# Splitting the experts' weights and summing their squares inside the attention steps, and loading the pieces back at the head of the z stage

## The diff under test

In `attend`, each of the 16 steps handles half an expert (step 4b + hg takes matrix hg % 2 of expert 2b + hg // 2). SP loads the matrix as fp32, GpSimd makes the high part and the low part, SP stores both to a DRAM tensor `w_d` (the store waits for the low part). In layer 0, ScalarE squares the matrix in four pieces between its exponentials, GpSimd adds the squares within each partition by halving, TensorE adds over the partitions in a new item "sum" of the plan in the following step, and VectorE copies the sums into `s1` or `s2`. At the head of `moe_input`, SP issues 16 loads that bring all parts back to SBUF, ahead of the z stores. In layer 0 the store of part of x to DRAM moves there too. `moe_weights` is gone. The scales' square root, maximum, reciprocal and product stand at the head of `moe_tiles`, over all experts at once. To make room in SBUF, the tables of `moe_route` are built in 8 chunks with two buffers instead of 4 chunks with all buffers. The diff, cut to its core:

```diff
@@ resident
+        self.w_d = [nc.dram_tensor(f"w_d{i}", (EXPERTS, 2, P, 4 * h), F16, kind="Internal").ap() for i, h in enumerate((1024, 512))]
@@ attend
+            W = 2 * self.H
+            wst = sb("wst", [P, 2, W])
+            wpt = sb("wpt", [P, 2, 2 * W], F16)
+            wsq = sb("wsq", [P, 2, W]) if layer == 0 else None
...
+            sum_at = (3, 0) if layer == 0 else None
...
+                if (g, a) == sum_at:
+                    plan.append(("sum",))
...
-            ring = [n for n, item in enumerate(plan) if item[0] in ("max", "nmT", "oT")]
+            ring = [n for n, item in enumerate(plan) if item[0] in ("max", "nmT", "oT", "sum")]
...
+            def pe_sum(pe, slot, s, hg):
+                par = hg % 2
+                pe.wait_ge(w_acc, s + 1)
+                if par == 0:
+                    for m in range(self.NH):
+                        mm = nc.tensor.matmul(pmx[:, slot, 0, m:m + 1], wsq[:, par, m * P:(m + 1) * P], w_ones[:, 0:1], start=True, stop=True, skip_group_check=True)
+                else:
+                    mm = nc.tensor.matmul(pmx[:, slot, 0, 0:D], w_ones[:, :], wsq[:, par, 0:D], start=True, stop=True)
+                mm.then_inc(w_sum, 1)
+
+            def dve_sum(dve, slot, b, hg):
+                dve.wait_ge(w_sum, SETS * b + hg + 1)
+                e = bass.ds(2 * b + hg // 2, 1)
+                dst, n = (self.s1[:, e, :], self.NH) if hg % 2 == 0 else (self.s2[:, e, :], D)
+                nc.vector.tensor_copy(dst.rearrange("p a n -> p (a n)"), pmx[:, slot, 0, 0:n]).then_inc(w_kept, 1)
@@ act_step, after the exponential u
+                    if layer == 0 and u in (3, 5, 7, 9):
+                        i = (u - 3) // 2
+                        if i == 0:
+                            act.wait_ge(w_in[hg % 2], (32 * b + 16 * (hg // 2)) + 16)
+                            if used(s - 1):
+                                act.wait_ge(w_sum, s - 1)
+                        piece = slice(i * W // 4, (i + 1) * W // 4)
+                        nc.scalar.activation(wsq[:, hg % 2, piece], wst[:, hg % 2, piece], ACT.Square).then_inc(w_sq, 1)
@@ attend, gpsimd
+                    def step(b, hg):
+                        s = SETS * b + hg
...
+                        pool.wait_ge(w_in[par], 32 * b + 16 * (hg // 2) + 16)
+                        if hg >= 2 or used(b):
+                            pool.wait_ge(w_out[par], 32 * b + 16 * (hg // 2))
+                        nc.gpsimd.tensor_copy(hi, src).then_inc(w_hi, 1)
+                        pool.wait_ge(w_hi, s + 1)
+                        nc.gpsimd.tensor_tensor(lo, src, hi, ALU.subtract).then_inc(w_lo, 1)
+                        if layer == 0:
+                            pool.wait_ge(w_sq, 4 * s + 4)
+                            n, k = W // 2, 0
+                            while n >= (self.H if par == 0 else D):
...
+                                nc.gpsimd.tensor_tensor(wsq[:, par, 0:n], wsq[:, par, 0:n], wsq[:, par, n:2 * n], ALU.add).then_inc(w_acc if last else w_ch, 1)
+                                n, k = n // 2, k + 1
@@ attend, sync: step(b, hg, last)
+                        if used(s):
+                            store_w(*((b, hg - 1) if hg else (b - 1, SETS - 1)))
+                        if not last or hg < SETS - 1:
+                            if layer == 0 and used(s):
+                                sp.wait_ge(w_sq, 4 * s)
+                            load_w(*((b, hg + 1) if hg < SETS - 1 else (b + 1, 0)))
                         if not last or hg == 0:
                             if used(s):
                                 sp.wait_ge(pv_done, NX * s)
@@ moe
-                self.moe_weights(layer)
@@ moe_input, sync, before the z stores
+                    for e in range(EXPERTS):
+                        for w, dst in enumerate((self.w1, self.w2)):
+                            sp.dma_start(dst[:, e, :, :, :].rearrange("p c w n -> p (c w n)"), self.w_d[layer][e, w, :, :]).then_inc(self.w_in, 16)
+                    if not twice:
+                        sp.dma_start(self.x_d.rearrange("(t p) d -> p t d", p=P), self.x[:, 0:EXPERTS, :]).then_inc(x_out, 16)
                     run(sp, slot)
@@ moe_route
-            N2, CH = 2 * TILES, 4
+            N2, CH = 2 * TILES, 8
...
+                        if c >= 2:
+                            dve.wait_ge(val1, c - 1)
+                            dve.wait_ge(val2, c - 1)
+                        tt(colh[:, c % 2, :, :], over_i(NC, XC), over_n(rc[:, 1, :], c, XC), ALU.is_equal).then_inc(col_set, 1)
+                        if c >= 2:
+                            dve.wait_ge(inv_ch, c - 1)
+                        tt(rowh[:, c % 2, :, :], over_i(NC, P), over_n(rc[:, 0, :], c, P), ALU.is_equal).then_inc(row_set, 1)
@@ moe_tiles, sync
+                    if layer == 0:
+                        sp.dma_start(g1[:, :, :], d["L0_g1c"]).then_inc(g_in, 16)
+                        sp.dma_start(b2[:, :, :], over_rows(d["L0_ffn_w2_g"])).then_inc(g_in, 16)
+                        sp.wait_ge(scaled, 2)
                     sp.dma_start(b2[:, :, :], ...).then_inc(b2_in, 16)
@@ moe_tiles, tensor and scalar
+                    pe.wait_ge(self.w_in, 16 * 2 * EXPERTS)
+                        nc.scalar.activation(self.s1[:, :, :], self.s1[:, :, :], ACT.Sqrt).then_inc(root, 1)
+                        nc.scalar.activation(self.s2[:, :, :], self.s2[:, :, :], ACT.Sqrt).then_inc(root, 1)
@@ moe_tiles, vector
-                    dve.wait_ge(b2_in, 16)
+                    if layer == 0:
+                        dve.wait_ge(g_in, 32)
+                        for i, (sc, g) in enumerate(((self.s1, g1), (self.s2, b2))):
+                            dve.wait_ge(root, i + 1)
+                            nc.vector.tensor_scalar(sc[:, :, :], sc[:, :, :], 1e-12, None, ALU.max).then_inc(scale_ch, 1)
...
+                            nc.vector.reciprocal(sc[:, :, :], sc[:, :, :]).then_inc(scale_ch, 1)
...
+                            nc.vector.tensor_tensor(sc[:, :, :], sc[:, :, :], g[:, :, :], ALU.mult).then_inc(scaled, 1)
                     turned(0, 0)
                     turned(1, 1)
                     tile(0, 0)
+                    dve.wait_ge(b2_in, 16)
```

More of the change, by code:

```diff
@@ L120, in build @@
                 self.project(layer)
[L121 to L125, removed]
+                self.H = (1024, 512)[layer]
+                self.NH = self.H // P
+                with ExitStack() as kept:
+                    if layer == 0:
+                        self.s1 = self.sb(kept, "s1", [P, EXPERTS, self.NH])
+                        self.s2 = self.sb(kept, "s2", [P, EXPERTS, D])
+                    with ExitStack() as hold:
+                        self.attn = self.sb(hold, f"attn{layer}", [P, TILES, D])
+                        self.attend(layer)
+                        self.out_project(layer)
+                    self.moe(layer)
     def resident(self, ctx):
@@ L641, in attend @@
             nm_mid = sem("nm_mid")
+            W = 2 * self.H
+            wst = sb("wst", [P, 2, W])
+            wpt = sb("wpt", [P, 2, 2 * W], F16)
+            wsq = sb("wsq", [P, 2, W]) if layer == 0 else None
+            w_ones = sb("w_ones", [P, P]) if layer == 0 else None
+            w_in, w_out = [sem("w_in0"), sem("w_in1")], [sem("w_out0"), sem("w_out1")]
+            w_set, w_hi, w_lo, w_sq, w_ch, w_acc, w_sum, w_kept = (sem(n) for n in ("w_set", "w_hi", "w_lo", "w_sq", "w_ch", "w_acc", "w_sum", "w_kept"))
             maxu = self.max_units(layer)
@@ L732, in runs @@
             def runs(item, hg, first, last):
-                if first and hg == 0 and (item == ("oT", 1) or item[0] == "pv" and item[3]):
+                if first and hg == 0 and (item in (("oT", 1), ("sum",)) or item[0] == "pv" and item[3]):
                     return False
@@ L745, in slot_free @@
                     pe.wait_ge(nmT_read, s + 2)
+                elif item[0] == "sum":
+                    pe.wait_ge(w_kept, s)
                 else:
@@ L928, in _ @@
                         step(B - 1, hg, True)
+                    store_w(B - 1, SETS - 1)
+                    for par in range(2):
+                        sp.wait_ge(w_out[par], 16 * STEPS // 2)
                 @block.tensor
@@ L944, in _ @@
                     pe.wait_ge(ones_in, 16 * 2 * SETS)
+                    if layer == 0:
+                        pe.wait_ge(w_set, 1)
                     def turn(b, first, last):
@@ L962, in turn @@
                                     pe_nmT(pe, slot, s + 1)
+                                elif item[0] == "sum":
+                                    pe_sum(pe, slot, s - 1, (hg - 1) % SETS)
                                 else:
@@ L976, in _ @@
                     pe_oT(pe, 0, STEPS - 1, 1)
+                    if layer == 0:
+                        pe_sum(pe, 1, STEPS - 1, SETS - 1)
                 @block.vector
@@ L1000, in turn @@
                                     dve_nm(dve, slot, s + 1)
```

(9 more changed lines are left out.)

202 lines of the change are left out of this document (46 added, 156 removed).

## The program it belongs to

```python
def _wn(v, g):
    n = jnp.sqrt(jnp.sum(v * v, axis=-1, keepdims=True))
    return v / jnp.maximum(n, EPS) * g[:, None]
for i in range(E):
    mask = jnp.any(top_idx == i, axis=1).astype(xf.dtype)[:, None]
    xm = xf * mask
    W1 = _wn(w1_v[i], w1_g[i])
    h = xm @ W1.T + b1[i]
    h = h * jax.nn.sigmoid(h)
    W2 = _wn(w2_v[i], w2_g[i])
    out = out + mask * (h @ W2.T + b2[i])
```

## Where the time went without the edit

| What | Value |
|---|---|
| Median of 3 runs | 2462.68 us (2458.42 to 2467.80) |
| The profiled execution, its own time | 2462.16 us |
| Its span | 2460.3 us, 53785 instructions |
| Mean granted TensorE clock | 0.845 |
| Busy: TensorE matmuls, VectorE, ScalarE, GpSimd | 74%, 64%, 46%, 25% of the span |
| Moved by DMA | 196.79 MB, 80 GB/s on average |

### Profiler output for the unedited kernel

One profiled execution on the slowest core, in us unless ns is written; L12 is line 12 of the kernel. 1 busy time (PEld: TensorE's weight loads), 2 busy tenths in 40 slices (PEclk: granted clock), 3 DMA queues, 4 the chain that ended last, 5 costly groups with the idle time before them and its releaser, 6 DMA issues. The chain is left out here.

```text
span 2460.3 us, 53785 instructions
## 1 busy us (share of the span) xinstructions
PE 1823.6 (74%) x17980; PEld 1306.3 (53%) x17981; DVE 1570.8 (64%) x2726; ACT 1123.6 (46%) x2192; POOL 608.6 (25%) x518
## 2 busy tenths in 40 slices
PE   4994989843688999999159689989887142199990
PEld 2773555643577999899135234433335132177770
DVE  3653777577355566566359589989865797355554
ACT  2662555442553434444035267767784441233332
POOL 0442000023003333333326500000000233155654
PEclk8996999955668999999579789999999555599995
DMA  4324332010531111111423421211100111422226
GB/s 138 115 108 137 100 100 78 16 61 29 203 105 61 50 46 49 47 47 43 154 81 147 154 58 46 65 48 46 46 3 16 48 42 38 146 75 80 80 75 219
DMA packets 160130, 196.79 MB, mean 80 GB/s; under 512 B 23188, under 2 KB 122676, under 8 KB 159460
## 3 DMA queue, kind: packets, MB, share of 16 engines
q1 hardware_dynamic: 144792, 153.72, 19.6%
q0 software_dynamic: 14976, 40.91, 5.5%
q10 hardware_dynamic: 204, 0.05, 0.0%
HBM read 125.97 MB, written 67.67 MB: 79 GB/s over the span
## 5 line engine op out<-in xcount | busy, mean ns | idle before, releaser
L832 DVE TENSOR_REDUCE a_mx<-a_pmx 128x4 f32<-128x512 f32 (+1 forms) x448 | 457.6, 1057 | 88.8 <-PE a_pmx L783 65.5
L880 ACT ACTIVATE a_probs<-a_pst 128x512 f32<-128x512 f32 (+2 forms) x832 | 421.9, 562 | 202.1 <-PE a_pst L799 165.4
L1841 PE MATMUL m_ph<-m_xT,m_w 128*128 128x256 f16 x2808 | 323.2, 275 | 20.8 <-DVE m_xT L1920 20.8
L1855 PE MATMUL m_py<-m_w,m_hh 128*128 x2808 | 319.3, 273 | 0.2 <-issue 0.2
L1841 PEld LDWEIGHTS m_ph<-m_xT,m_w 128*128 x2808 | 273.1, 99 | 63.7 <-issue 30.5
L1855 PEld LDWEIGHTS m_py<-m_w,m_hh 128*128 128x128 f16 x2808 | 268.3, 98 | 35.3 <-issue 2.4
L812 PE MATMUL a_pacc<-a_probs,a_V 128*32 128x256 f32 (+4 forms) x3456 | 247.2, 368 | 0.7 <-ACT a_probs L880 0.3
L1803 POOL DMA_INDIRECT m_y_d<-m_y,m_give x156 | 154.3, 989 | 345.4 <-DVE m_y L1916 329.7
L1926 DVE CAST m_hh<-m_hf 128x512 f16<-128x512 f32 x234 | 101.9, 436 | 210.0 <-ACT m_hf L1891 108.9
L1889 ACT ACTIVATE m_hf<-m_ph,m_b,m_s 128x256 f32<-128x256 f32 x312 | 157.2, 561 | 126.6 <-PE m_ph L1841 117.2
L1797 POOL DMA_INDIRECT m_xr<-z_d,m_take x156 | 152.1, 975 | 224.2 <-issue 221.9
(11 more groups left out here) (227 smaller groups left out, 3097.4 us busy)
## 6 DMA issues: line engine op xcount, KB each, us to landing
v_d<-p_vt SPq DMA_DIRECT2D x16, 1024.0 KB, 4.6
parts_d<-p_part SPq DMA_DIRECT2D x64, 256.0 KB, 2.6
a_V<-v_d SPq DMA_DIRECT2D x32, 512.0 KB, 3.9
m_got<-m_y_d SPq DMA_DIRECT2D x32, 512.0 KB, 5.8
a_Qs<-parts_d SPq DMA_DIRECT2D x192, 64.0 KB, 2.2
a_Ks<-parts_d SPq DMA_DIRECT2D x192, 64.0 KB, 2.2
z_d<-m_zh SPq DMA_DIRECT2D x16, 512.0 KB, 2.9
m_st<-L_w1T SPq DMA_DIRECT2D x8, 1024.0 KB, 4.8
```

Of the source, the lines that this page charges most:

```text
L832: nc.vector.tensor_reduce(mx[:, part, :, ps[0]:ps[0] + len(ps), i], src, AX.X, ALU.max).then_inc(m_done, 1)
L880: nc.scalar.activation(probs[:, (hg * NV + g) % NGB, 2 * a + u % 2, 0:w], pst[:, bank(hg, u), 0:w], ACT.Exp, scale=HD ** -0.5).then_inc(ex ...
L1841: mm = nc.tensor.matmul(ph[:, (G * par + g) % 4, q * ROWS:(q + 1) * ROWS], self.w1[:, bass.ds(e, 1), c, wp, m * P:(m + 1) * P].rearrange(" ...
L1855: mm = nc.tensor.matmul(py[:, a, 0:D], hh[:, par, m, hp, a * P:(a + 1) * P], self.w2[:, bass.ds(e, 1), m, wp, :].rearrange("p a n -> p (a ...
```

## On the chip

New time over old: 0.9608, so faster.

The changed kernel takes 2367.51 us (median of 4 runs, 2359.67 to 2371.35) against 2463.01 for the kernel before, measured beside it: a ratio of 0.9608 (95%: 0.9577 to 0.9639), 95.5 us saved. The forecast was 2360.0, the range 2322 to 2412. The profiled execution took 2371.35 us (span 2369.3, clock 0.851) against 2462.16.

A forecast was written before the change was run, and what follows sets the result against it. Both weights stages were taken as fully on the path, with TensorE setting layer 0's attention pace. Terms -174.9 + 28 + 2 + 29 + 15 - 1 = -102 against 2462.2 gave 2360 us, range 2322 to 2412.

The forecast's parts named there:

- TensorE's sums: Attention of layer 0: sums over partitions cost 0.96 us after even and 0.36 after odd steps, 10.6 us in all.
- ScalarE's squares: Attention of layer 0: squares partly exposed between exponentials, 0.9 us a step, 14.4 us; bounds 0 and 38.
- The port: Attention of layer 0: GpSimd's traffic slows VectorE's maxima chain by 0.2 us a step, 3 us; bounds 0 and 67.
- the step of layer 0 is above 16 us: Attention of layer 0: a sign that the prediction is wrong; the step took 12.7 us before the change.
- rival (d): Attention of layer 0: GpSimd sets the step and stalls TensorE, 23.5 us a step, total 2505 us; chance 0.05.
- z (29): Layer 0's z stage: stores wait behind 16 loads on one queue, delaying the third cast to zh; +29 us.
- Tiles (15): Head of layer 0's tiles: gains' load, 13 us reciprocal and other scale work delay the first matmul; +15 us, 10 to 18.
- Layer 1 (+2, 0): Layer 1: attention +2 us, between 0 and 34; z 0, its loads hidden by the longer chain.
- (a): z stage: the weights do hide, as stores pass loads or the queue drains faster; 2331 us, chance 0.10.
- (c): Attention: maxima for Qs come late behind weight transfers on one queue, 3 us a step; 2408 us, chance 0.08.
- (b): Attention: the maxima chain meets GpSimd's subtraction each step, 33 to 67 us more; say 2400 us, chance 0.14.
- The phase argument: Attention of layer 0: GpSimd's subtraction has just ended and additions have not begun when VectorE's maxima chain runs; margin about 1 us.

The follow-up runs named there:

- experiment 1: The changed kernel without TensorE's sums and VectorE's copies of them in layer 0, scales' inputs constant: 2351.6 us, 0.9534 of the kernel before; attention 272.9 us.
- experiment 7: The changed kernel with GpSimd's last addition writing fp16 and TensorE's sums in fp16: 2344.6 us, 0.9515 of the kernel before; attention 269.2 us.
- experiment 5: The changed kernel without sums and additions, squares of 8 columns, GpSimd still waiting for the squares: 2344.2 us, 0.9511 of the kernel before; attention 264.5 us.
- experiment 3: The changed kernel with layer 0's weight transfers cut to one partition of 128 from the third on: 2364.3 us, 0.9578 of the kernel before; attention 292.5 us.
- experiment 4: The changed kernel with layer 0's z stores issued between the expert loads: 2354.6 us, 0.9543 of the kernel before; z 75.4 us.
- experiment 8: The changed kernel with layer 0's scales made by exp(-0.5 ln s) on ScalarE: 2362.0 us, 0.9573 of the kernel before; tiles 445.6 us.
- experiments 2: The changed kernel without layer 0's sums, squares and additions, SP's load waiting for `w_lo`: 2387.8 us, 0.9680 of the kernel before; attention 307.5 us.

## Review

### Why the prediction was right, and where its terms were not

The direction, the likeliest case and the total hold: 2360 forecast, 2367.5 measured. Two terms missed by more, on opposite sides: attention of layer 0 was 24 us too cheap, z 9 too dear. That these offset in part is luck, and so is some of what follows.

- **What goes** (-174.9): -174.5.
- **TensorE's sums (10.6): the term that failed.** They take 21.4 us. The step was "eight fp32 matmuls of 8 columns took 0.96 us": the x8 of that row counts rows, and an fp32 matmul has two, so it was four matmuls. A sum after an even step took 1.95 us, twice 0.96. The same misreading halved the other price. The kernel before had this very operation in its weights stage, where the count gives it away: 8 experts times 2 times 8 matmuls of one column, 128, stand as 256 rows.

```profile
L1269 PE MATMUL m_pss<-m_ones,m_sq 128*128 128x1 f32 x256 | 43.9, 306 | 25.7 <-ACT m_sq L1238 25.7
```

- **TensorE's clock (not in the sum).** The rest of PE's work became 18 us longer at a clock of 0.88. The forecast took PE's durations at the clock of before. Half of it or more comes with the fp32 sums: 8.5 of the 18 come back without sums (experiment 1), 15 with sums in fp16 (experiment 7).
- **ScalarE's squares (14.4).** Not confirmed. PE's idle time in the stage's window grew from 29.6 to 42.6 us, 13 against the 17 forecast for squares and port. But PE is idle for 44.5 us in experiment 5 too, where the squares have 8 columns and nothing is added. The forecast saw a square in front of the copy of the accumulated output; PE's wait for that copy is 11.1 us before, 14.3 in the change and 14.1 in experiment 5. So the idle time is not shown to be the squares', and the closeness of 13 to 17 is luck.
- **The port (3).** L880 takes 5.6 us in place of 16 x 0.18 = 2.9, so 2.7. But this is one instruction, the 3.05 us at 246.60, and not 0.2 us a step.
- **What stays open:** without sums, squares and additions, attention is still 20 us above the kernel before (264.5 against 244.9), and the forecast had nothing for that but the port's 3. PE is busy 5.6 us longer, at a clock of 0.93, and idle 15 us longer. Some of the idle time has a name in the trace of experiment 5: 5.0 us in six waits for Qs, a gap at the loop's turn of 6.7 us in place of 3.2, 3.0 us more for the copies of the accumulated output, 1.8 more for the negated maxima. The step across the loop's turn takes 22 us there against 16, by SP's transfers of the maxima; what stretches it wasn't tried. Not moving the weights takes 4 us off (experiment 3), within the scatter.
- **The prediction's own mark, "the step of layer 0 is above 16 us", was passed:** 16.3 us on average between SP's 15 sends of maxima. By that mark the account of attention was wrong, and only the total was right. The sums and the clock passed it, and not a late GpSimd: POOL is busy 148 of 267.5 us, 55%, and rival (d) has nothing for it. SP waits for POOL once, for 7.6 us, before the last store, while PE still works.
- **z (29):** +20.2, the mechanism as told and shown by experiment 4. The rate was off: I took 0.34 MB per us; the loads ran at 414 GB/s with a DMA share of 1.01, so the third cast came 49 us after the first load in place of 59. The Trainium skill (HBM Reference, section "Specifications (TRN2)") gives about 425 GB/s for a core that streams alone. The row agrees; an estimate by that figure in place of 0.34 gives +18 us, right within a few us.
- **Tiles (15):** +13.8; the first product 23.4 us into the stage against 25.5 forecast, and 9.9 without the reciprocal (experiment 8).
- **Layer 1 (+2, 0) and routing (-1):** -1.9, -0.8 and -0.5, all within 4 us.
- **Rivals.** (a) did not happen: z paid. (c) did not: the waits of the changed kernel's stage show none of PE for Qs, though experiment 5 has 5.0 us of them. (b) is real and a phase away: experiments 2 and 5 differ by 43 us of attention, about the length by which the chain is stretched, and in their traces they differ in when GpSimd starts. The phase argument, which gave (b) 0.14, came out right by narrow margins. By its own numbers an odd step's work would end at 9 + 10.4 - 12.7 = 6.7 us, inside the chain at 5.4 to 7.1, had the step stayed at 12.7; the step became longer, and GpSimd starts 1.3 to 2.5 us behind the chain.

### What to carry to other kernels

- Before pricing an instruction from a row with a count, check what the count counts: here an fp32 matmul gave two rows, and the sums' price was half of what it should have been. Sums by ones are worth doing in fp16 where their accuracy allows.
- Work that is moved to GpSimd beside a short VectorE chain is free or dear by its phase alone; the waits that keep it behind the chain were worth 43 us here, and an edit on a third engine that shifts it by half a microsecond gave back 6 us.
- Where bulk loads and small stores that others wait for share a queue, issue the loads in portions behind the stores (18 us here, in one stage).

### What the runs showed that was not expected

- Fewer instructions made the stage slower: 272.9 to 307.5 us when squares, additions and the waits for them were left out.
- The fp32 sums, 21.4 of PE's 224.9 busy us, went with a fall of the stage's mean granted clock from 0.95 to 0.88, worth 15 us on other matmuls. The clock falls within 5 us behind such a sum, after PE was busy through all of it.
- Attention with the same code took 296.5, 297.2 and 300.3 us, and 306.6 with one operation changed; the first two are executions of one kernel.
- Loads of 1 MB with rows of 8 KB ran at 414 GB/s over 45 us, where the earlier trace rows had 326 at a share of 0.92.
